# Four fused layers on one core: router arithmetic and expert sort of the last shared tile placed earlier

### What is the reference?

```python
for e in range(2):                       # shared experts, all tokens
    h = silu(x_flat @ s_w1[e].T) * (x_flat @ s_w3[e].T)
    shared_out = shared_out + h @ s_w2[e].T
s = sigmoid(router_in @ W_router.T)      # router_in = [x, cond]
_, topk_idx = top_k(s + router_bias, 2)
gates = s_sel / (denom + 1e-9)           # of the two chosen
for e in range(8):                       # routed experts
    h = gelu(x_flat @ r_w1[e].T)
    routed_out = routed_out + h @ r_w2[e].T * gates_full[:, e:e + 1]
out = (shared_out / 2 + routed_out) / 4
# then layer 4: a recurrence over the 64 steps
```

### Which lines change?

`ROUTER_AT` stays 1. `SORT_AT` goes from 3 to 1: `sort_pe` follows the layer-1 products of chunk 1 in place of chunk 3, `sort_dve(0)` and `sort_dve(1)` follow the gating of chunk 1, and `sort_dve(2)` that of chunk 2. In the last tile, the three thirds of the router's arithmetic stand in front of chunk 1's gating on VectorE, and no longer behind it.

```diff
         ROUTER_AT = 1
-        SORT_AT = 3
+        SORT_AT = 1
...
             def shared_dve(c, T, between):
                 if c > 0:
                     lo(c - 1, T)
+                if T == NT - 1 and c == ROUTER_AT:
+                    for third in range(3):
+                        router_math(dve, T, third)
                 wait(dve, act_ready, SHC * T + c + 1)
                 wait(dve, layer1_done, GRP * T + 2 * c + 2)
...
                 if c == 0:
                     router_logits(T)
-                if T == NT - 1 and c == ROUTER_AT:
-                    for third in range(3):
-                        router_math(dve, T, third)
```

### What did one profiled run look like?

The page is one execution under the profiler, slowest core; times in us unless marked ns, Lnnn a source line. Parts: engine busy times, 40 slices in busy tenths (PEclk is TensorE's granted clock), DMA queues, the critical chain, the costliest instruction groups (busy, mean ns, idle before and its releaser), DMA issues. The chain is left out here.

```text
span 865.9 us, 15026 instructions
## 1 busy us (share of the span) xinstructions
PE 767.4 (89%) x5216; PEld 674.5 (78%) x5216; DVE 600.3 (69%) x1111; ACT 414.5 (48%) x835; POOL 334.1 (39%) x379
## 2 busy tenths in 40 slices
PE   6897487999999999999999977996998998999896
PEld 6865276778787878878787856986997998899675
DVE  2388929988878788878878653444875776677274
ACT  2389535555555644555562413442554455455143
POOL 2223204434242333433333074775443442462462
PEclk9899868999899998999999997997999999999899
DMA  9960096000000000000010225884434343442211
GB/s 364 410 259 1 0 365 217 1 25 1 1 25 1 25 0 25 1 1 25 0 38 1 74 97 164 282 283 136 134 107 145 120 138 110 147 123 86 80 56 43
DMA packets 64248, 89.05 MB, mean 103 GB/s; under 512 B 5552, under 2 KB 53552, under 8 KB 64176
## 3 DMA queue, kind: packets, MB, share of 16 engines
q1 hardware_dynamic: 57744, 71.13, 23.9%
q0 software_dynamic: 6144, 16.79, 6.0%
q10 hardware_dynamic: 288, 0.17, 0.1%
HBM read 47.18 MB, written 40.89 MB: 102 GB/s over the span
## 5 line engine op out<-in xcount | busy, mean ns | idle before, releaser
L1353 PE MATMUL PS<-xh,w13h 128*128 128x512 f32 x256 | 106.0, 414 | 3.1 <-DVE xl L1107 3.1
L1354 PE MATMUL PS<-xl,w13h 128*128 128x512 f32 x256 | 104.7, 409 | 0.0
L1355 PE MATMUL PS<-xh,w13l 128*128 128x512 f32 x256 | 103.6, 405 | 0.0
L687 POOL TENSOR_TENSOR cnd<-cnd,gates 128x512 f32<-128x512 f32 x16 | 22.8, 1428 | 196.7 <-ACT cnd L850 196.7
L737 POOL DMA_INDIRECT sorted_x<-ring,slot_of x64 | 63.7, 995 | 60.5 <-DVE slot_of L1188 30.4
L869 ACT ACTIVATE hh<-hbuf 128x512 fp32r<-128x512 f32 x64 | 40.2, 629 | 93.6 <-DVE hbuf L1116 89.0
L1219 DVE TENSOR_TENSOR bl<-PS,bh 128x512 fp32r<-128x512 f32 (+1 forms) x48 | 32.1, 669 | 65.4 <-ACT bh L899 65.4
L1649 PEld LDWEIGHTS PS<-hid,whT 128*128 128x128 f32 x512 | 62.1, 192 | 15.4 <-ACT hid L934 15.4
L752 POOL DMA_INDIRECT picked<-sorted_y,slot_by_step x64 | 62.9, 982 | 29.0 <-issue 27.0
L770 POOL TENSOR_TENSOR o<-z,hid 128x128 f32<-128x128 f32 x64 | 32.3, 505 | 106.6 <-ACT hid L934 106.4
L1649 PE MATMUL PS<-hid,whT 128*128 128x64 f32 x512 | 67.7, 275 | 6.0 <-ACT hid L934 5.9
(11 more groups left out here) (216 smaller groups left out, 2309.5 us busy)
## 6 DMA issues: line engine op xcount, KB each, us to landing
sorted_x<-zero SPq DMA_DIRECT2D x4, 2944.0 KB, 19.5
rows_in<-sorted_x SPq DMA_DIRECT2D x44, 256.0 KB, 3.2
sorted_y<-by SPq DMA_DIRECT2D x44, 256.0 KB, 2.6
w_raw<-in_wst_dram SPq DMA_DIRECT2D x10, 512.0 KB, 11.3
Xs<-in_xs_dram SPq DMA_DIRECT2D x8, 512.0 KB, 9.7
Tz<-in_tz_dram SPq DMA_DIRECT2D x8, 512.0 KB, 10.8
xT<-in_xt_dram SPq DMA_DIRECT2D x8, 512.0 KB, 11.5
x_rows<-rowbuf SPq DMA_DIRECT2D x16, 256.0 KB, 2.4
```

Of the source, the lines that this page charges most:

```text
L1353: pe.matmul(o, wh, bh, start=first, stop=False, **kw)
L1354: pe.matmul(o, wh, bl, start=False, stop=False, **kw)
L1355: return pe.matmul(o, wl, bh, start=False, stop=last, **kw)
```

### How fast was the old version?

| | |
|---|---|
| median of 3 runs | 866.23 us (862.43 to 868.74) |
| profiled execution | 867.64 us, its span 865.9 us |
| mean granted TensorE clock | 0.938 |
| PE busy | 767.4 us (89%) |
| DVE busy | 600.3 us (69%) |
| ACT busy | 414.5 us (48%) |
| POOL busy | 334.1 us (39%) |

### What was expected?

The prediction took most of the kernel as bound by TensorE, but the routed stage's start by the serial chain from the slots. It counted 6.3 us for earlier slots and nothing for the clock, giving 860.0 us, range 856.0 to 864.5 us.

### What happened to the run time?

The kernel now needs 1.1% less time.

| | before | changed |
|---|---|---|
| median, first comparison | 866.16 us (6 runs) | 856.61 us (855.5 to 858.16, 6 runs) |
| ratio, 95% interval | | 0.989 [0.9866, 0.9914] |
| profiled execution | 867.64 us, span 865.9 us | 857.65 us, span 855.9 us |
| mean granted TensorE clock of it | 0.938 | 0.951 |
| PE busy in it | 767.4 us | 760.4 us (89%) |

What follows compares the result with a forecast made beforehand.

Steps and rivals of the forecast that it cites:

- Slots 6.3 us earlier: Last tile: router's arithmetic in VectorE's idle time, then the sort, give the slots near 490.1 us, 6.3 us earlier.
- TensorE waits about 1 us at the counting products: Inside the shared tile, TensorE reaches its counting products about 1 us before the choices are there and waits that long.
- the 1.1 us that were reckoned: End of the shared tile: 513.6 us before the change, forecast to come near 514.7 us with it.
- From the slots to the first transpose all is as before: Start of the routed stage: 26.5 us run in series from slots to first transpose, so earlier slots move the stage.
- The two limits nearly meet: Start of the routed stage: first transpose near 516.6 us; shared tile ends near 514.7 us, its last sums about 1.5 us later.
- Nothing for the granted clock: Restart of TensorE at the routed stage: no gain counted for a better granted clock after the shorter idle time.
- The danger named: Shared tile: TensorE's wait drops its clock, VectorE delays chunks 2 and 3, tile ends 9 us later or more; about 868 us.

### Why the gain was forecast, and came out larger

The forecast was 860.0 us with a range of 856.0 to 864.5 us. The median of 856.61 us lies in it by 0.6 us, and the outcome of over 1% faster had been given a chance of only 0.23. The mechanism held step by step up to the first transpose; the size of the whole gain was forecast too low.

**The main cause.** The routed stage opened 9.3 us after TensorE had finished the shared experts, because its first rows were still being sorted and scattered. The change makes the slots of those rows (the places to which they are scattered) known 6.3 us earlier, and the first transpose follows 6.6 us earlier (36.2 us behind the last tile's sigmoid in place of 42.9). Two runs isolate this. With half of the first scatters left out and the order of before, the same wait vanished (first transpose after 35.0 us, released by the shared tile's last sums) and the kernel took 854.2 us. With the same scatters left out of the changed kernel nothing more was won (857.3 us).

**Slots 6.3 us earlier: right.** The forecast put the router's 4.2 us into VectorE's idle time in front of chunk 1's gating and had the sort follow at once. The slots came 10.05 us behind the sigmoid's start in place of 16.39 us, 6.3 us earlier.

**TensorE waits about 1 us at the counting products: right.** It stood for 0.94 us, and the last sums of the shared tile came 1.2 us later for it (34.78 against 33.58 us), close to the 1.1 us that were reckoned.

**From the slots to the first transpose all is as before: right.** It is a chain of 16 scatters, their landing and a load: 26.47 us before (496.42 to 522.89), 26.17 us in the changed kernel (487.79 to 513.96), and 25.9 to 26.8 us in all six traces that keep the 16 scatters. The scatters' rows end too early to show this alone: the last one's ends at 509.26 us, and the load that waits for it to land is issued at 511.24 us. The Trainium skill's page "Perfetto Trace Analysis", section "DMA Instruction — SWDGE (GPSIMD)", says that the profiled end of such an instruction is the end of its descriptors' generation and not of the transfer; the 2 us between the two rows agree.

**The two limits nearly meet: right.** In the changed kernel the shared tile's last sums end at 513.81 us and the first transpose starts at 513.96 us, while the trace names the load of sorted rows as its releaser. With half of the first scatters left out of the changed kernel, the load was issued 4.1 us earlier and the first transpose moved by nothing.

**Nothing for the granted clock: the step that missed, and what it explains.** The forecast counted 6.3 us, and 9.5 us were measured. Of the difference, 0.3 us lie in the stretch from the sigmoid to the first transpose. About 0.7 us lie behind it. Around the restart after 9.3 us of idleness the granted clock was 0.54 of full speed (515 to 530 us, idle until 522.89 us), with steps of 0.21 us between the products of the routed experts' first layer, which is the lower of its two levels (1.2 GHz; at the upper one the steps are 0.12 us). After 1.5 us of idleness the same 15 us had 0.89. From the first transpose to the table's products (L1609) it took 16.6 and 16.5 us in two traces of the kernel before, and 15.8 and 15.9 us in two of the changed one.

The rest, 1 to 2 us, is not shown as anything. All 48 runs of the kernel before average 865.2 us and all ten of the changed one 856.3 us: 8.9 us apart, with a 95% interval of about 7.4 to 10.4 us worked out from their spread. The 6.6 to 6.9 us of the stretch (in the first and the second pair of traces) and the 0.7 us of the restart make 7.3 to 7.6 us, which lies near the lower end of it. The traces show no third place either: from the first transpose to the end of the span the kernel before took 343.0 and 341.8 us, the changed one 341.9 and 342.2 us.

The mean granted clock of whole executions looks like a lead and is none. It is 0.952 and 0.954 in two sets of runs of the changed kernel and 0.947 and 0.949 in two of the kernel before. But it counts idle time too. The busy time of each engine, PEclk, DMA share and GB/s between 505 and 545 us, before and then changed:

```profile
505.00:545.00 40.00, 27.59 (x173) 24.60 (x172) 12.04 (x20) 10.02 (x16) 22.94 (x24) 0.83 0.47 154
```
```profile
505.00:545.00 40.00, 35.42 (x251) 32.64 (x250) 16.92 (x26) 13.84 (x24) 23.68 (x25) 0.96 0.62 200
```

A difference of 0.13 over 40 us is 0.006 over the whole span, which is all of the difference of the means. In front of 505 us the clock was 0.93 and 0.94 in the two traces of the kernel before and 0.94 in both of the changed one; from 545 to 850 us it was 0.97 and 0.99 before, and 0.97 in both of the changed one. So the better mean is the idle time and the restart seen once more, and no further gain.

**The earlier sigmoid was no gain.** In the first pair of traces the last tile's sigmoid came 2.3 us earlier in the changed kernel. In second traces of both kernels it came at 476.04 and 475.96 us. The instructions in front of it are the same. The Trainium skill's page "TensorE: Matmul & The Clock Gate", section "What's actually happening", says that the count of slow products at the start of one and the same kernel varies from run to run. The traces here agree in kind, though at another place than the start: in the first trace of the kernel before the granted clock was 0.57 from 468 to 472 us, and in its second trace and in both of the changed kernel it was 1.00 there.

**Both halves of the change are needed.** With the router's arithmetic alone in front of the gating the stretch shortened by 2.5 us: before, VectorE had reached the sort 2 us after the counts were there, because the router's arithmetic had made it late for two chunks. With the sort alone moved, TensorE stood for 4.96 us at the counting products, the shared tile ended 6.7 us later, and the stretch shortened by 1.2 us. Together they give 6.6 us, more than the sum. The forecast did not see that VectorE's queue was part of what it saved.

**The danger named did not come.** The wait of TensorE inside the shared tile was to drop its granted clock; with 0.94 us of waiting the clock stayed at 1.00 from 480 to 513 us, while the 4.96 us of waiting in the kernel with the sort alone moved did bring it down, to 0.64 between 483.8 and 488.0 us. VectorE's bunched work was to delay the gatings of chunks 2 and 3 and with them the shared tile. Chunk 3's gating was indeed late (494.00 us, 16.3 us behind the sigmoid, against 11.0), but from 485.01 us to its last product at 512.10 us TensorE's rows show no wait: it takes a chunk's gated result three chunks later, and the lateness fitted in between.

### What carries over to other kernels?

Where a stage opens with a wait for a long serial chain, look at what lets the chain start and not at the busy shares. Put the arithmetic that feeds it into idle time of its engine ahead of the next wait, and move the consumer to where its input is just ready; moved further, the engine that runs in order stands still and the stage in front pays. Stop when the end of the stage in front is the releaser. For scatter between executions, take two traces of each kernel and count from an event behind the unchanged part. Do not match runs of two kernels by their mean granted clock when one of them idles longer: the idle time is in that mean.

### What did the runs show of the hardware?

The same instructions between two sigmoids of neighbouring tiles took 43.4 us in two traces and 41.7 to 41.9 us in six, depending on whether the granted clock dropped to its lower level in them. The kernel with the sort alone moved scattered most, from 856.2 to 870.3 us in ten runs, at mean clocks from 0.961 down to 0.938: one idle time of 5 us inside a dense stretch came with a spread wider than the whole gain of the change. That the one causes the other is not shown.

In the kernel before, the granted clock fell while TensorE was idle (513.57 to 522.89 us) and stayed down after work had come back: it was 1.00 from 513 to 516 us, 0.54 from 516 to 519 us, 0.50 from 519 to 528 us and 1.00 again from 531 us. In the changed kernel, after 1.47 us of idleness, it was 1.00 from 513 to 516 us and 0.61 from 516 to 519 us, with TensorE busy for 2.81 of these 3 us.
